# Second attention's output and the mixture of experts run as one stage, unrolled, with the inverse square root by Newton steps

**Trace summary.** One profiled execution on the slowest core, in us unless ns is written; L12 is line 12 of the kernel. 1 busy time (PEld: TensorE's weight loads), 2 busy tenths in 40 slices (PEclk: granted clock), 3 DMA queues, 4 the chain that ended last, 5 costly groups with the idle time before them and its releaser, 6 DMA issues. The chain is left out here.

```text
span 926.9 us, 15207 instructions
## 1 busy us (share of the span) xinstructions
PE 748.0 (81%) x5016; PEld 355.3 (38%) x5016; DVE 731.8 (79%) x1369; ACT 678.6 (73%) x1431; POOL 183.7 (20%) x206
## 2 busy tenths in 40 slices
PE   6789889889978768433588999999864999979996
PEld 2333333333333223103332111112452776747764
DVE  5899999999999586577658999996356677757776
ACT  3799998999898435431347888888523998969985
POOL 0000000000000000000059181000000765636654
PEclk9799999999899899755599999999975999989999
DMA  4111121111040500520011010100000000000000
GB/s 153 40 63 35 35 69 35 35 69 35 34 139 1 147 1 1 190 85 0 1 34 35 2 35 1 36 1 2 1 1 1 2 2 13 2 16 2 2 13 12
DMA packets 34100, 32.03 MB, mean 35 GB/s; under 512 B 4896, under 2 KB 29728, under 8 KB 34016
## 3 DMA queue, kind: packets, MB, share of 16 engines
q1 hardware_dynamic: 33872, 30.85, 10.3%
q10 hardware_dynamic: 144, 0.13, 0.0%
HBM read 14.13 MB, written 1.05 MB: 16 GB/s over the span
## 5 line engine op out<-in xcount | busy, mean ns | idle before, releaser
L1721 POOL CAST o<-o 128x512 f16<-128x512 f32 x144 | 120.7, 838 | 217.9 <-ACT o L1712 215.3
L373 DVE TENSOR_REDUCE neg_max<-PS 128x2 f32<-128x1024 f32 x128 | 155.9, 1218 | 7.1 <-PE PS L231 7.0
L783 DVE TENSOR_REDUCE neg_max<-PS 128x2 f32<-128x1024 f32 x128 | 149.8, 1221 | 13.3 <-PE PS L630 11.6
L738 ACT ACTIVATE exp_ring<-PS 128x512 f32<-128x512 f32 x256 | 137.4, 601 | 17.8 <-PE PS L662 17.4
L1781 DVE TENSOR_TENSOR o<-o 128x512 f16<-128x512 f32 x144 | 101.8, 716 | 55.4 <-POOL o L1721 34.1
L1673 PE MATMUL PS<-w_high,o 128*128 128x128 f16 x576 | 104.0, 219 | 6.9 <-DVE o L1781 6.9
L240 PE MATMUL PS<-ident,exp_ring 128*128 128x128 f32 x512 | 84.2, 289 | 26.9 <-ACT turned L315 26.4
L1676 PE MATMUL PS<-w_high,o 128*128 128x128 f16 x576 | 103.8, 219 | 0.0
L1675 PE MATMUL PS<-w_low,o 128*128 128x128 f16 x576 | 103.8, 219 | 0.0
L240 PEld LDWEIGHTS PS<-ident,exp_ring 128*128 128x128 f32 x512 | 57.1, 144 | 110.7 <-issue 72.6
L305 ACT ACTIVATE exp_ring<-PS,neg_max 128x512 f32<-128x512 f32 x128 | 90.6, 708 | 11.9 <-DVE neg_max L373 10.1
(11 more groups left out here) (289 smaller groups left out, 1327.5 us busy)
## 6 DMA issues: line engine op xcount, KB each, us to landing
q_stack<-qk_parts SPq DMA_DIRECT2D x57, 128.0 KB, 2.3
k_stack<-qk_parts SPq DMA_DIRECT2D x57, 128.0 KB, 2.3
qk_parts<-in_piwT SPq DMA_DIRECT2D x1, 2048.0 KB, 9.1
w_stage<-in_fcT SPq DMA_DIRECT2D x8, 256.0 KB, 4.7
w_stage<-in_prT SPq DMA_DIRECT2D x8, 256.0 KB, 3.5
x_transposed<-in_xT SPq DMA_DIRECT2D x4, 256.0 KB, 5.3
V<-in_patT SPq DMA_DIRECT2D x1, 512.0 KB, 4.9
spread<-in_spread SPq DMA_DIRECT2D x1, 512.0 KB, 5.6
```

Source lines behind the costliest of these rows:

```text
L373: nc.vector.tensor_reduce(M.nm0[:, n % 4, :], PS[:, bank:bank + 2, :], AX.X, ALU.max, negate=True)\
L738: nc.scalar.activation(M.Pr[:, n % RING, :], PS[:, 4 + n % 3, :], ACT.Exp, scale=A.scale).then_inc(exp_done, 1)
L783: nc.vector.tensor_reduce(cols, PS[:, bank:bank + 2, :], AX.X, ALU.max, negate=True).then_inc(freed, 1)
L1721: nc.gpsimd.tensor_copy(M.hh[n % Q][:], M.sq[n % Q][:]).then_inc(hi_done, 1)
```

**Old kernel.**

| | before |
|---|---|
| median of 3 runs | 928.26 us (928.2 to 929.15) |
| profiled execution | 928.7 us, its span 926.9 us |
| PE busy | 748.0 us (81%) |
| DVE busy | 731.8 us (79%) |
| ACT busy | 678.6 us (73%) |
| GpSimd busy | 183.7 us (20%) |
| mean granted clock of TensorE | 0.91 |

**Computes.**

```python
x = _layernorm(x + _L1_attn_ref(x, ...))       # ctx @ W_out + b_out + X, B = 4, S = 512, D = 128
x = _layernorm(x + _L1_ffn_ref(x, ...))

def _L1_ffn_ref(x, router_w, w_fc, w_proj, shared_fc, shared_proj):
    flat = x.reshape(T, D)
    probs = softmax(flat @ router_w.T)          # 8 experts
    topk_p, topk_i = top_k(probs, 2)
    combine = ... topk_p / max(topk_p.sum(-1), 1e-9) ...
    for e in range(E):
        out = out + square(relu(flat @ w_fc[e].T)) @ w_proj[e].T * combine[:, e:e + 1]
    out = out + square(relu(flat @ shared_fc.T)) @ shared_proj.T
```

**Patch.** The two functions become one, `experts`, fully unrolled over 144 units on every engine. The output of batch 0 alone is made ahead of the units. Between the units of batch b the engines do pieces of batch b + 1: its 16 transposes and four products, division and addition, normalization, its transposes, logits and the ranking, now batch by batch. The square root and the reciprocal of both normalizations are replaced by a first guess from the bits and three Newton steps on DVE. `hidden` runs four units ahead with three banks (before: three ahead with four banks), and the buffers of the half-precision parts are six deep (before four). The copies of `x` and `comb` at each batch's start are gone.

```diff
+    LEAD, HB, OB, RB, SB, Q = 4, 3, 2, 3, 4, 6
 def hidden:                        # PE
-                pe.wait_ge(h_free, U * g + u + 1)
+                if n >= A.HB:
+                    pe.wait_ge(h_free, n - A.HB + 1)
 ...
-            with pe.Fori(0, B // 2) as i:
-                for u in range(HB - 1):
-                    hidden(u, 2 * i)
-                for n in range(2 * U):
-                    ahead = n + HB - 1
-                    if ahead < 2 * U:
-                        hidden(ahead % U, 2 * i + ahead // U)
-                    project(n % U, 2 * i + n // U)
+            for n in range(A.LEAD):
+                hidden(n)
+            for n in range(N):
+                if n + A.LEAD < N:
+                    hidden(n + A.LEAD)
+                project(n)
+                b, u = n // U + 1, n % U
+                if b < B:
+                    if A.tile(u, 0) is not None:
+                        turn_o(TPB * b + A.tile(u, 0))
+                    if A.tile(u, 3) is not None:
+                        turn_cx(TPB * b + A.tile(u, 3))
+                    if A.tile(u, 6) is not None:
+                        project_cx(TPB * b + A.tile(u, 6))
+                    if u == 25:
+                        turn_x3(b)
+                    if u == 28:
+                        route(b)
 # ACT, after relu and square of unit n
+                if n == 1:
+                    exp(0)
+                if b < B:
+                    if A.tile(u, 7) is not None:
+                        take_cxT(TPB * b + A.tile(u, 7))
+                    if u == 29:
+                        take_x3T(b)
+                    if u == 30:
+                        high_x3T(b)
+                    if u == 34:
+                        exp(b)
 # DVE
+                def step(self):
+                    link(nc.vector.scalar_tensor_tensor(out=self.u, in0=self.r, scalar=-0.5, in1=self.v,
+                                                        op0=ALU.mult, op1=ALU.mult))
+                    link(nc.vector.tensor_tensor(self.u, self.u, self.r, ALU.mult))
+                    link(nc.vector.scalar_tensor_tensor(out=self.r, in0=self.u, scalar=1.5, in1=self.r,
+                                                        op0=ALU.add, op1=ALU.mult))
+                def guess(self):
+                    for t in range(TPB):
+                        ins = nc.vector.bn_aggr(self.mv[:, t, :], self.stats[:, t, :])
+                    link(ins)
+                    link(nc.vector.tensor_scalar(self.v, self.mv[:, :, 1], EPS_LN, None, ALU.add))
+                    link(nc.vector.tensor_scalar(self.r.bitcast(I32), self.v.bitcast(I32), -0.5, 1597463007.0,
+                                                 ALU.mult, ALU.add))
+                    self.step()
+            for n in range(N):
+                ...
+                nc.vector.tensor_tensor(M.hl[n % A.Q], M.sq[n % A.SB], M.hh[n % A.Q], ALU.subtract).then_inc(lo_done, 1)
+                b, u = n // U, n % U
+                if b == 0 and 1 <= u <= 4:
+                    weigh(0, u)
+                elif b and u in (0, 2, 3):
+                    weigh(b, (2, None, 3, 4)[u])
+                if b:
+                    if u == 4:
+                        statistics(b - 1)
+                    elif u == 7:
+                        after.guess()
+                    elif u == 11:
+                        after.step()
+                        after.step()
+                    elif u == 15:
+                        finish(b - 1)
+                if n >= NF + 1 and u % NF == 1:
+                    combine(n // NF - 1)
+                if b + 1 < B:
+                    if A.tile(u, 2) is not None:
+                        divide(TPB * (b + 1) + A.tile(u, 2))
+                    if A.tile(u, 8) is not None:
+                        add(TPB * (b + 1) + A.tile(u, 8))
+                    if u == 20:
+                        dve.wait_ge(y_added, TPB * (b + 2))
+                        before.statistics(x_of(b + 1))
+                    elif u == 22:
+                        before.guess()
+                    elif u == 23:
+                        before.step()
+                        before.step()
+                    elif u == 24:
+                        before.scale(x_of(b + 1), x_of(b + 1), x3)
+                    elif u == 31:
+                        take_lo(b + 1)
+                    elif u == 32:
+                        weigh(b + 1, 0)
+                    elif u == 35:
+                        weigh(b + 1, 1)
```

More of the change, by code:

```diff
@@ L1038, in _ @@
             pe.wait_ge(M.ffn_in, 16 * M.n_ffn)
[L1041 to L1060, removed]
 def ffn(nc, M):
@@ L1443, in _, with tile, turned_bank, back_bank @@
             link(nc.vector.reciprocal(M.rstd[:], M.stdz[:]))
-def l1_output(nc, M):
-    PS = M.PS
+class Plan2:
+    NF = FF // P
+    U = NX * NF
+    N = B * U
+    LEAD, HB, OB, RB, SB, Q = 4, 3, 2, 3, 4, 6
+    @staticmethod
+    def tile(u, first):
+        i, r = divmod(u - first, TPB)
+        return i if r == 0 and 0 <= i < TPB else None
+    @staticmethod
+    def turned_bank(t):
+        return (5, 0)[t % 2] if t < TPB else 5
+    @staticmethod
+    def back_bank(t):
+        return (6, 1)[t % 2] if t < TPB else 6
+    @staticmethod
+    def y_bank(t):
+        return (7, 2)[t % 2] if t < TPB else 7
+def experts(nc, M):
+    A, PS = Plan2(), M.PS
+    NF, U, N = A.NF, A.U, A.N
+    I32 = mybir.dt.int32
     ctx = ExitStack()
     def sem(name):
-        return ctx.enter_context(nc.semaphore(f"out1_{name}"))
+        return ctx.enter_context(nc.semaphore(f"moe_{name}"))
     with ctx:
@@ L1469, in l1_output @@
         x3T_h = sem("x3T_h")
-        lo = sem("lo")
+        x3T_l = sem("x3T_l")
         logit = sem("logit")
@@ L1473, in l1_output @@
         lsub = sem("lsub")
[L1474 to L1606, removed]
-            link(nc.vector.tensor_scalar(one, one, 1e-9, None, ALU.max))
-            link(nc.vector.reciprocal(two, one))
-            link(nc.vector.tensor_scalar(two, two, 1.0 / WSCALE, None, ALU.mult))
-            link(nc.vector.memset(M.comb[:], 1.0 / WSCALE))
-            link(nc.vector.tensor_tensor(M.comb[:, :, 0:NE], M.rt[:, 1], spread(two, NE), ALU.mult))
@@ L1615, in moe @@
-def moe(nc, M):
-    PS = M.PS
-    NF = FF // P
-    U = NX * NF
-    HB, OB = 4, 3
-    Q = 4
-    ctx = ExitStack()
-    def sem(name):
-        return ctx.enter_context(nc.semaphore(f"moe_{name}"))
-    with ctx:
         h_ready = sem("h_ready")
@@ L1636, in moe @@
         o_free = sem("o_free")
-        own = sem("own")
-        var = sem("var")
-        std = sem("std")
-        carried = sem("carried")
         y_ready = sem("y_ready")
@@ L1643, in moe, with logits, turn_o, turn_cx @@
         block = ctx.enter_context(nc.Block())
+        def logits(b):
+            return PS[:, 6, 256:256 + TPB * NE].rearrange("p (t e) -> p t e", e=NE)
         @block.tensor
         def _(pe):
-            pe.sem_inc(p_done, Q)
-            def hidden(u, g):
-                e, f = u // NF, u % NF
-                pe.wait_ge(h_free, U * g + u + 1)
-                cols = slice(e * FF + f * P, e * FF + (f + 1) * P)
-                xh, xl = M.xTh[:, bass.ds(g * S, S)], M.xTl[:, bass.ds(g * S, S)]
-                out = PS[:, u % HB, :]
+            def turn_o(t):
+                last = t - 2 if t < TPB else t - 1
+                if last >= 0:
+                    pe.wait_ge(cx, last + 1)
+                for g in range(4):
+                    mm = pe.transpose(PS[:, A.turned_bank(t), g * P:(g + 1) * P], M.o[:, g, t * P:(t + 1) * P], M.ident[:])
+                mm.then_inc(oT, 1)
+            def turn_cx(t):
+                pe.wait_ge(cx, t + 1)
+                last = t - 2 if t < TPB else t - 1
+                if last >= 0:
+                    pe.wait_ge(cxT_c, last + 1)
+                if t >= TPB:
+                    pe.wait_ge(lsub, t // TPB)
+                pe.transpose(PS[:, A.back_bank(t), 0:P], M.cx[t % 2][:], M.ident[:]).then_inc(cxT, 1)
+            def project_cx(t):
+                pe.wait_ge(cxT_c, t + 1)
+                last = t - 2 if t < TPB else t - 1
+                if last >= 0:
+                    pe.wait_ge(y_added, last + 1)
+                if t >= TPB:
+                    pe.wait_ge(x3T_l, t // TPB)
+                pe.matmul(PS[:, A.y_bank(t), 0:D], M.cxT[t % 2][:], M.Wo1[:], start=True, stop=True).then_inc(y, 1)
+            def turn_x3(b):
+                pe.wait_ge(x3, b + 1)
+                for t in range(TPB):
+                    mm = pe.transpose(PS[:, 7, t * P:(t + 1) * P], M.x[:, TPB * b + t, :], M.ident[:])
+                mm.then_inc(x3T, 1)
+            def route(b):
+                pe.wait_ge(x3T_c, b + 1)
+                for i in range(TPB):
+                    t = TPB * b + i
+                    mm = pe.matmul(logits(b)[:, i, :], M.xT[:, t * P:(t + 1) * P], M.rT[:], start=True, stop=True)
+                mm.then_inc(logit, 1)
+            def hidden(n):
```

(278 more changed lines are left out.)

46 lines of the change are left out of this document (19 added, 27 removed).

**Outcome.** Run time went down by 2.7%.

The changed kernel takes 904.82 us (median of 4 runs, 902.0 to 907.09) against 928.70 us (928.2 to 932.78) for the kernel before: a ratio of 0.9732, 95% interval 0.9691 to 0.9773. That is 24 us less; 899 us was forecast, and the time lies inside the range of 888 to 911.

A forecast was written before the change was run, and what follows sets the result against it. TensorE was taken to set the units' pace, with DVE barely binding the two middle batches. 928.3 - 40.5 - 10 - 5 + 16.5 + 5 + 3 + 1.7 = 899 us, range 888 to 911.

The forecast's parts named there:

- 40 us of work in front of the units: Between batch 0's addition and the first unit: units start near 671.5 us and not 712, 40.5 us saved.
- The loop's turn and the square roots: In the units: the loop's turn saves some 10 us, and waits for square roots between batches some 5.
- TensorE's own pieces: Output and routing streamed between units at full clock: 5.5 us of TensorE for each of three batches, 16.5 in all.
- DVE in the units: Two middle batches need some 54 us of DVE, TensorE 52.6: 3 us added there, 5 us over all for uneven pieces.
- The end: After the units: the end grows by 1.7 us of Newton steps.
- The slower end that was feared: In-order pieces delay DVE's remainder in every unit; starved TensorE falls to half clock, 1.72 us a unit: 932 us, slower 0.02.

**Why the prediction was right, and where a term was off.**

**The main cause of the gain: 40 us of work in front of the units went.** The forecast had 40.5 us, with only batch 0's attention output made ahead of the units. From the last product of the second attention to the first unit it is 15.7 us, before 55.8 us: 40.1 us less. Newton's guess and steps take 2.2 us there, as a lone chain of eleven instructions of 0.16 to 0.17 us, and the ranking no longer stands in it.

**The loop's turn and the square roots: forecast 15 us, measured 12.9 us.** TensorE's waits there came to 8.3 us at the turn, where 10 were forecast, and 4.6 us at the two square roots. None is left at either place. With the loop unrolled alone the kernel took 920.0 us for 930.7, and its part from the attention's end on was 9.0 us shorter (8.3 of it in the units): unrolling is 9.0 of the 23.6 us, and putting the output and the routing between the units, with the rest of the change, gave the other 14.6.

**TensorE's own pieces: forecast 16.5 us, measured 13.9 us.** In the units the 120 small matmuls of three batches take 13.9 us, 4.6 a batch. Beside dense matmuls a transpose of 128 columns takes 0.11 us, and a batch's pieces no longer wait for one another.

**The step that failed: DVE in the units, forecast 5 us of unevenness and 3 us of excess, measured 14.2 us.** That is 16.8 us of waits for the remainder (DVE's subtraction in each unit, whose result the second product reads), less the 2.6 us that TensorE waited in the units before at other places than the turn and the roots. I summed DVE's work over a whole batch (54 us against 52.6 for TensorE) and called it barely bound. The sum was near: in the longest batch DVE was busy 53.6 us, 55.1 with the short gaps between its instructions; but that batch lasted 57.3 us. And 7.8 of the 16.8 us lie in the first and the last batch, where DVE was busy only 47.8 of 55.2 and 42.5 of 49.0 us. Two things lie under it, both shown by runs:
- DVE goes in program order, and the next remainder stands behind whole pieces. At every one of the waits the cast that the remainder needs had ended 0.9 to 5.0 us before, so it was DVE's queue that was late. Where two or three pieces meet, TensorE uses up its lead and waits; where none is, DVE idles and the time doesn't come back. With 54 small Newton instructions left out, some 14 us of DVE's work, the units took 10.3 us less. With the same work, but one normalization put behind another, they took 5.1 us more.
- GpSimd's cast to half precision, one in each unit, makes DVE's instructions longer. I priced the small ones at 0.17 us and a gap, from a stretch in which GpSimd stood still. With the cast cut to a quarter, a batch's DVE work was 6.0 us less, TensorE's waits in the units were 5.0 us in place of 16.8, and the units 12.4 us shorter.

The contention has a page in the Trainium skill, "SBUF — State Buffer", section "Who interferes with whom": a DVE instruction with two inputs in SBUF contends with a GpSimd instruction that reads SBUF, and `tensor_reduce` never does on this chip. The traces agree in kind: the product with both inputs in SBUF took up to 0.58 us beside the casts and 0.16 us without, while the reduction of 32 elements kept 0.175 us on average. An instruction with one tensor input lengthened too: the maximum with a constant on 4 elements took 0.38 us on average beside the casts and 0.19 us with them cut to a quarter.

**The end: forecast 1.7 us more, measured 1.2 us.** Eleven instructions on four elements (two for the guess, nine for the steps), 0.20 us from start to start, stand in place of a root and a reciprocal.

**The sum.** Forecast: -40.5 - 15 + 16.5 + 8 + 1.7 = -29.3 us. Measured, in the same terms: -40.1 - 12.9 + 13.9 + 14.2 + 1.2 = -23.7 us, beside 23.6 us from the traces' stretches and 23.9 us between the medians. The slower end that was feared, with TensorE starved down to half clock, did not come: its longest wait for a remainder was 1.7 us, and its granted clock was 1.00 from 673.7 us to the last matmul. The 1.72 us a unit that this end was reckoned with stood on no row; at half clock the matmuls of 512 columns stood 0.43 us apart, so a unit's three alone would take 1.3 us. The terms missed by more than their sum did, which is in part luck: 6.2 us too little for DVE's waits and 2.1 us too much for the turn and the roots stand against 2.6 us too much for TensorE's pieces and 0.5 us for the end.

Open is how much of the last 14.6 us each of its parts carries (the overlap, the Newton steps, the deeper buffers), since they were changed together.

**What to carry to other kernels.**

When work is moved under an engine that is nearly full, add it up over the few units that the buffers can bridge, not over the whole stage: here DVE was busy 53.4 of 57.0 us of a batch, had idle time in it, and still kept TensorE waiting. Price small instructions from a stretch in which their neighbours work as they will after the move. And if pieces must be placed, look first where the in-order engine idles in the trace of the kernel after; two pieces side by side cost more than the same two apart.

**What the runs showed of the hardware.**

- The same DVE instruction on 4 elements, with two inputs in SBUF, took 0.16 us with GpSimd idle and a median of 0.31 us (up to 0.58 us) beside its casts; with the casts cut to a quarter it was back at 0.16 us.
- The second attention, the same code in each kernel, took 180.7 to 180.8 us in five profiled executions and 193.6 us in the sixth. There the granted clock, full from 474.5 us on, was 0.50 from 498 to 536 us, the lower of its two levels, 1.2 GHz; in the other five it stayed full. What TensorE did before the fall doesn't tell them apart: it was busy 3.8 of 5 us from 490 to 495 us there, and 3.8 in one of the others. The cause is open. A difference of 13 us in the whole time can thus come from code that an edit doesn't touch, which is why the stretches were compared.
- The turn of the hardware loop cost 8.3 us of TensorE's time. TensorE was idle for 3.7 us with nothing that it waited for in the profile, then did twelve matmuls at half clock, and waited again for a remainder. The unrolled stage has none of it at that place.
